# Capacity experts of a two-layer gated decoder: the expert loop written out, and the up weights' splits moved to the front of the down half

**Profile.** How to read it: one execution, slowest core, us unless ns; L and a number is a source line. 1 busy time by engine, 2 the same in 40 slices (tenths; PEclk the granted TensorE clock), 3 DMA queues, 4 the chain that set the end, 5 groups by cost and what they waited for, 6 DMA issues and landing times. The chain is left out here.

```text
span 872.9 us, 14710 instructions
## 1 busy us (share of the span) xinstructions
PE 642.1 (74%) x4856; PEld 477.7 (55%) x4856; DVE 512.1 (59%) x1634; ACT 419.6 (48%) x810; POOL 341.1 (39%) x474
## 2 busy tenths in 40 slices
PE   3988898299989899999034877988778530168894
PEld 3777785167867777787012444555445420056672
DVE  1477666656666656553025578777773448866552
ACT  1355431275676577665111656755556220066572
POOL 2233343476426524742111444534444220226552
PEclk9999999689999999999555879888988755579988
DMA  5253223265336425621111213321200121024452
GB/s 187 74 179 101 74 98 133 58 206 153 75 95 157 116 57 142 156 28 24 37 42 45 75 45 85 92 71 60 66 26 26 50 100 57 27 65 119 140 107 31
DMA packets 73871, 75.93 MB, mean 87 GB/s; under 512 B 8037, under 2 KB 66449, under 8 KB 73553
## 3 DMA queue, kind: packets, MB, share of 16 engines
q1 hardware_dynamic: 61217, 59.32, 21.5%
q0 software_dynamic: 10928, 15.57, 9.9%
q10 hardware_dynamic: 1664, 0.27, 0.2%
HBM read 52.20 MB, written 22.94 MB: 86 GB/s over the span
## 5 line engine op out<-in xcount | busy, mean ns | idle before, releaser
L1881 DVE CUSTOM_DVE_ANT_0 c_sn<-c_ps_s,k_mask 128x128 f32<-128x128 f32 (+1 forms) x256 | 75.8, 352 | 56.1 <-PE c_ps_s L2019 55.8
L1403 PE MATMUL b_ps_y<-e_w2h,b_hh 128*128 128x256 f16 x320 | 87.3, 273 | 0.2 <-DVE b_hl L1285 0.2
L1403 PE MATMUL b_ps_y<-e_w2h,b_hl 128*128 128x256 f16 x320 | 87.2, 273 | 0.0
L1403 PE MATMUL b_ps_y<-e_w2l,b_hh 128*128 128x256 f16 x320 | 87.2, 273 | 0.0
L1713 POOL TENSOR_SCALAR_AFFINE_SELECT c_pr<-c_pr 128x512 f32<-128x512 f32 x64 | 42.8, 670 | 113.5 <-ACT c_pr L1772 112.5
L1210 POOL DMA_INDIRECT res<-b_y,b_s_idx x40 | 67.4, 1684 | 38.3 <-ACT b_y L1249 28.8
L1285 DVE TENSOR_TENSOR b_hl<-b_h,b_hh 128x640 f16<-128x640 f32 x64 | 52.7, 825 | 46.2 <-ACT b_hh L1232 43.5
L1196 POOL DMA_INDIRECT e_xg<-rows,e_g_idx x35 | 39.4, 1126 | 89.2 <-DVE e_g_idx L1327 75.4
L2047 PE MATMUL c_ps_v<-c_pr,k_vx 128*64 128x256 f32 (+1 forms) x512 | 65.5, 384 | 5.1 <-POOL c_pr L1713 4.8
L1366 PE MATMUL b_ps_h<-b_xh,e_w1h 128*128 128x320 f16 x256 | 57.8, 308 | 9.4 <-ACT b_h L1227 8.4
L1772 ACT ACTIVATE c_pr<-c_ps_t 128x768 f32<-128x768 f32 x64 | 51.6, 807 | 16.0 <-PE c_ps_t L2033 15.9
(11 more groups left out here) (415 smaller groups left out, 1773.1 us busy)
## 6 DMA issues: line engine op xcount, KB each, us to landing
e_w<-in_L_ffn_W_dram SPq DMA_DIRECT2D x16, 1024.0 KB
d_w<-in_L_ffn_W_down_dram SPq DMA_DIRECT2D x8, 640.0 KB
k_ks<-kT SPq DMA_DIRECT2D x48, 64.0 KB, 2.7
c_qs<-q SPq DMA_DIRECT2D x48, 64.0 KB, 2.4
d_w<-in_L_ffn_W_up_dram SPq DMA_DIRECT2D x4, 682.0 KB
rows<-a_rows SPq DMA_DIRECT2D x8, 264.0 KB, 2.6
rows<-c_rows SPq DMA_DIRECT2D x8, 264.0 KB, 2.2
a_x_in<-in_x_dram SPq DMA_DIRECT2D x8, 256.0 KB, 3.0
```

The lines of the kernel that those rows point to most:

```text
L1403: last = pe.matmul(ps_y[(j + CT) % 2][:, 0:D], a, b[:, f, :], start=(f == 0 and k == 0), stop=(f == FC - 1 and k == 2))
L1881: dve.tensor_tensor_reduce(sn[r][:, a:b], ps_s[:, r, a:b], mask[:, a:b], -1.0, 3.0e38, ALU.add, ALU.min, mx[g % 2][:, q, r, j:j + 1]).then ...
```

**Old kernel.**

| | us |
|---|---|
| median of 3 runs (lowest, highest) | 878.27 (874.48, 882.12) |
| the profiled execution, its own time | 874.66 |
| its span in the trace | 872.9 |
| TensorE matmul busy, whole span | 642.1 (74%) |
| VectorE busy | 512.1 (59%) |
| ScalarE busy | 419.6 (48%) |
| GpSimd busy | 341.1 (39%) |

**Reference program.**

```python
x = x + tanh(g_xattn[0]) * L0_xattn(layernorm(x), ctx, ...)
x = x + tanh(g_ffn[0])   * L0_ffn(layernorm(x), ...)     # this stage
x = x + tanh(g_xattn[1]) * L1_xattn(layernorm(x), ctx, ...)
x = x + tanh(g_ffn[1])   * L1_ffn(layernorm(x), ...)

# L0_ffn: T = 2048 tokens, top 2 of E = 8 experts, cap = 640
for e in range(E):
    ...                                  # idx: the first 640 tokens that chose expert e
    x_e = x_flat[idx]
    y_e = gelu(x_e @ W1[e] + b1[e]) @ W2[e] + b2[e]
    ...                                  # w: this expert's share of the token's score
    y_flat = y_flat.at[idx].add(y_e * w[:, None])
    ...                                  # tokens over the cap fall to one shared ffn
```

**Patch.** The engine loop over experts 0 to 5 is replaced by a Python loop that writes all eight experts out, so that every address and every awaited value is a constant. In the down half, ScalarE makes the four high parts of the next expert's `w1` ahead of the first scaling, where it made one ahead of each of the first four; VectorE makes the four low parts ahead of the first eviction, where it made one ahead of each of the first four. The splits of `w2` stay where they were, one behind each of the first four tiles.

```diff
@@ def pipeline(step)
             def run(eng):
                 step(-1, 1, False, True, False)
-                with eng.Fori(0, E // 2 - 1) as i:
-                    step(i * 2, 0, True, True, True)
-                    step(i * 2 + 1, 1, True, True, True)
-                step(E - 2, 0, False, True, True)
-                step(E - 1, 1, False, False, True)
+                for e in range(E):
+                    step(e, e % 2, e + 2 < E, e + 1 < E, True)
             return run
...
@@ ScalarE, down half
+                if rows and products:
+                    act.wait_ge(s_w1, (e + 2) * 16)
+                    act.wait_ge(s_ph, (e + 1) * FC)
+                    for part in up:
+                        act.activation(part[1], part[0], ACT.Copy, scale=WS).then_inc(s_wh1, 1)
                 for j in range(CT):
-                    if rows and products and j < WP:
-                        if j == 0:
-                            act.wait_ge(s_w1, (e + 2) * 16)
-                            count(act, s_ph, (e + 1) * FC)
-                        act.activation(up[j][1], up[j][0], ACT.Copy, scale=WS).then_inc(s_wh1, 1)
                     if products:
                         act.wait_ge(s_yb, e * CT + j + 1)
...
@@ VectorE, down half
+                if rows and products:
+                    for k, part in enumerate(up):
+                        dve.wait_ge(s_wh1, (e + 1) * WP + k + 1)
+                        dve.scalar_tensor_tensor(out=part[2], in0=part[0], scalar=WS, in1=part[1], op0=ALU.mult,
+                                                 op1=ALU.subtract).then_inc(s_wl1, 1)
                 for j in range(CT):
-                    if rows and products and j < WP:
-                        dve.wait_ge(s_wh1, (e + 1) * WP + j + 1)
-                        dve.scalar_tensor_tensor(out=up[j][2], in0=up[j][0], scalar=WS, in1=up[j][1], op0=ALU.mult,
-                                                 op1=ALU.subtract).then_inc(s_wl1, 1)
                     if products:
                         dve.wait_ge(s_py, e * CT + j + 1)
```

More of the change, by code:

```diff
@@ L1107, in run @@
                 step(-1, 1, False, True, False)
-                with eng.Fori(0, E // 2 - 1) as i:
-                    step(i * 2, 0, True, True, True)
-                    step(i * 2 + 1, 1, True, True, True)
-                step(E - 2, 0, False, True, True)
-                step(E - 1, 1, False, False, True)
+                for e in range(E):
+                    step(e, e % 2, e + 2 < E, e + 1 < E, True)
             return run
         def count(eng, what, value):
-            if not isinstance(value, int) or value > 0:
+            if value > 0:
                 eng.wait_ge(what, value)
@@ L1134, in step @@
             def step(e, u, slots, rows, products):
-                if rows and not (isinstance(e, int) and e + 2 >= E):
+                if rows and e + 2 < E:
                     sp.wait_ge(s_wl1, (e + 2) * WP)
@@ L1139, in step @@
                     load_down(e + 2)
-                if isinstance(e, int) and e == -1:
+                if e == -1:
                     sp.dma_start(k["bq"][:], col(ins["L1_xattn_bq"])).then_inc(s_kld, 16)
@@ L1189, in step @@
             def step(e, u, slots, rows, products):
-                if slots or isinstance(e, int) and e == -1:
+                if slots or e == -1:
                     pool.wait_ge(s_gi, e + 3)
@@ L1199, in step @@
                             .then_inc(s_g[u], 16)
-                if isinstance(e, int) and e == -1:
+                if e == -1:
                     second_attention_fills()
-                if isinstance(e, int) and e == E - 2:
+                if e == E - 2:
                     second_attention_members()
@@ L1262, in of @@
             def of(table, e):
-                return table[:, e, :] if isinstance(e, int) else \
-                    table[:, bass.ds(e, 1), :].rearrange("p a b -> p (a b)")
+                return table[:, e, :]
             def step(e, u, slots, rows, products):
                 v = 1 - u
-                if isinstance(e, int) and e == E - 2:
+                if e == E - 2:
                     second_attention_members()
@@ L1294, in step @@
                     count(dve, s_y, e * CT)
-                    dve.tensor_copy(gate[v][:], xg[v][:, :, D + e + 1] if isinstance(e, int) else
-                                    xg[v][:, :, bass.ds(D + 1 + e, 1)].rearrange("p a b -> p (a b)"))\
-                        .then_inc(s_gate, 1)
+                    dve.tensor_copy(gate[v][:], xg[v][:, :, D + e + 1]).then_inc(s_gate, 1)
                     dve.tensor_copy(b1[v][:], of(b1T[:].rearrange("p (e c) -> p e c", e=E), e + 1))\
@@ L1324, in step @@
                         dve.wait_ge(s_who, e + 3)
-                        if not (isinstance(e, int) and e < 0):
+                        if e >= 0:
                             dve.wait_ge(s_g[u], (e - u) * (8 * CT) + 16 * CT)
```

**After the run.** The edit saved 0.75% of the run time.

| | before | changed |
|---|---|---|
| median of 16 runs (lowest, highest), us | 877.43 (873.23, 882.12) | 870.04 (867.00, 876.92) |
| the profiled execution's span, us | 872.9 | 869.5 |

The ratio is 0.9925, 95% interval 0.9902 to 0.9948: 6.6 us faster, between 4.6 and 8.6. (The two medians differ by 7.4 us, which lies inside that interval.) The forecast was 868 us, and it gave 0.60 to a gain of over 1% and 0.35 to a change within 1%; the measured gain stays within 1% over its whole interval.

What follows compares the result with a forecast made beforehand. TensorE was taken to set the pace in the eight capacity experts, about 29 us each, hardly stopping except at turns. Restarts 6.2 us plus order 4 us made 10.2 us off 878.3, or 868 us, between 862.5 and 875.

Steps and rivals of the forecast that it cites:

- the term of 4 us: At the experts' turns: up splits first make the last eviction timely; 4 of 5.4 us of TensorE's waits counted as gain.
- the first term: At the expert loop's two restarts: writing the loop out gives back 6.2 us.
- two restarts give back 2 x 3.1 = 6.2 us: Expert loop's restarts: written out, no engine jumps back, Gelu and Copy need no new table; 6.2 us gained.
- the first eviction moves back by an estimated 1.5 us, which the second bank covers: VectorE's down half: with up splits first, the first eviction comes an estimated 1.5 us later, covered by the second bank.
- the last one comes on time, and the waits at the turns go: End of down half: only a down split between evictions, last one on time; remaining waits, 5.4 us, can go, 4 counted.
- The strongest way to slower: Seven turns in straight code each meet a late instruction stream costing 3.1 us: 15.5 us more, 894; slower by over 1%: 0.05.

**Why the prediction was right in its range and wrong in one of its two terms.**

The prediction was a gain of 10.2 us, in two terms: 6.2 us from the loop's restarts and 4 us from the new order of the splits. Measured: 6.6 us, between 4.6 and 8.6. The time, 870.04 us, lies in the range of 862.5 to 875. That owes something to luck: the term of 4 us had the wrong sign, the range was wide enough to hold the first term alone, and the loop gave back more than was counted. The chance of 0.60 for a gain of over 1% stood on the wrong term; the gain was 0.75%.

In what follows, the up half of an expert runs from TensorE's first up product to its first down product, the down half from there to the next expert's first up product; the passage between the two, to the next expert, is the turn. The stretch is all of it, from expert 0's first up product to expert 7's first down product. These times come from one trace of each kernel.

**The main cause of the gain is the written-out loop.** With the loop written out and the old order kept, the kernel took 0.988 of the time before (0.9844 to 0.9917), and the stretch fell from 222.0 to 215.6 us. With the new order alone and the loop kept, the kernel got slower, 1.0041 of the time before (1.0014 to 1.0068), and the stretch was 225.6 us.

**Step "two restarts give back 2 x 3.1 = 6.2 us": right, a little short.** The up halves of experts 2 and 4 took 18.4 us and take 14.9, so 3.5 us each. The reason given, the table load that delays the first Gelu, was right but is only part of the price. At each pass of the loop ScalarE loaded the table of Gelu again, for 1.28 us, between the last scaling and the first Gelu that TensorE was waiting for; in straight code the trace shows a single load among the experts, in the up half of expert 0. With the loop written out and two table loads put back at these turns, the up halves took 18.0 and 16.3 us: 1.4 us for the load, and 1.7 us more where TensorE's granted clock fell behind the 2 us of idling (0.57 in the four microseconds after it, against 1.00 at the other). The prediction did not name this fall; it was in the 3.1 us that were read from the trace before, where the clock fell at both restarts (0.57 and 0.61). With the loop kept and the order changed it fell at one of the two, so a restart does not cost 3.5 us in every execution. The Trainium skill, "ScalarE activation tables: per-element evaluation and per-set limits", section "Table sets in the compiler and the runtime", says that the back end places table loads per block. The traces agree, with a load at 240.82 and 301.79 us in the loop and none there without it. The Trainium skill, "ScalarE: Activation LUTs", section "What ACT_TABLE_LOAD costs", gives about 1283 ns for the load and about 1380 ns for a drain with it. The first agrees with the 1.28 us here; the second does not show: the Gelu started 0.02 us after the load's end, and an up half grew by 1.4 us. Writing the loop out also has a small price: the one load that is left comes at 185.53 us, when expert 0's first products are done, where the loop had it at 178.76, while ScalarE was idle; TensorE waits 0.4 us for it, and expert 0's up half grew from 16.0 to 16.5 us.

**Not in the prediction: the loop costs at its other turns as well.** With the old order and no loop, the up halves of experts 1, 3 and 6 fell from 15.2 to 14.9 us. The first Gelu comes 3.15 us after TensorE's passage to the up products instead of 3.5. Three such turns are about 1 us. Whether that is the registers in the addresses and waits was not tried apart.

**Step "the first eviction moves back by an estimated 1.5 us, which the second bank covers": failed in its second half.** It moved back by 1.7 us (from 4.0 to 5.7 us behind the start of the down half). The second bank covers about 1.3 of these and not the rest: all seven down halves take 14.0 us, where six took 13.7 and the last 13.3, and the trace shows TensorE's weight load waiting seven times for an eviction, where it never did before. Over seven experts this is 2.3 us against the kernel that has the loop written out and the old order (98.2 against 95.9 us of down halves). With two of the four low parts moved behind the first eviction, that eviction started at 4.5 us and the down halves were back at 13.8 (the last at 13.3); but the up halves behind them grew to 16.0 us, and the kernel took 0.9984 of the time before (0.9951 to 1.0018).

**Step "the last one comes on time, and the waits at the turns go": failed, and this is the term of 4 us.** By the traces its true size is a loss of 2.2 us: with both edits the stretch is 217.8 us, with the loop alone written out 215.6. The runs of these two kernels lie too close to tell them apart, but the order alone, with the loop kept, cost 3.6 us of the kernel's time (1.2 to 6.0). At all six turns that have gathers in the down half before them, the last eviction did come earlier, 0.9 or 1.6 us after TensorE's passage instead of 2.3 (2.5 at one). But the Gelu did not follow: at five of the six it comes 3.1 to 3.2 us after the passage with either order (3.9 or 4.1 at the sixth), in the changed kernel behind an idle ScalarE. The lateness of eviction and Gelu was not in the queue of splits ahead of them but in the release from TensorE, the 1.86 us for which VectorE was idle ahead of the last eviction and whose cause the prediction could not see. With the loop alone written out, at the turn from expert 1 to 2, TensorE's last down product ended at 243.63 us, and the eviction that waits for it started at 245.78. With the gathers of experts 2 to 7 left out, and the rest as in the kernel with the old order and no loop (one run), the eviction came 0.4 us and the Gelu 1.9 us after the passage, TensorE's wait was gone at all six turns, and the stretch was 210.2 us. Moving the weight loads away from the turn did nothing (215.3 us). So the wait of each turn goes with the gathers that GpSimd issues in the down half before it, and neither order of the splits took it away. The wrong reading was to put down to the order an idle time of VectorE for which the trace named no work ahead of it (its releaser is "remote").

**The strongest way to slower, a late instruction stream at each turn in straight code (894 us): did not happen.** Experts 1 to 5 of the changed kernel have up halves of 14.9 us, none longer than in the loop; expert 6 has 15.6 us where it had 15.2. No turn comes near the 3.1 us more that this way needed.

**What stays open.** How the gathers hold up the release: neither the last eviction nor the first Gelu waits on them in the program. It may be their own transfers, or the five scatters of the expert, which GpSimd issues behind them: with the gathers the first scatter comes 1.1 us before TensorE's passage, without them 8.0 us before. No run parts the two. It is no fixed delay either, since with two low parts behind the first eviction and the same gathers the Gelu came 4.2 to 4.3 us after the passage. Why one of the six turns, that to expert 5 or 6, is worse than the others in three of the kernels with the loop written out (its up half is 0.6 to 0.9 us longer) is open too. Also open is the rest of the sum: the stretch accounts for 4.2 of the 6.6 us by one trace of each kernel, and these traces differ by as much where the code is the same (the stretch starts 3.5 us later in the changed kernel's, and what follows it is 2.6 us shorter).

**What to carry to other kernels.**

An engine loop whose body uses a table function can pay a table load per pass, as this one did, and the price is what the engine behind it loses: look whether TensorE idles through it, and whether its granted clock falls after. Before you reorder work to let an engine start earlier, read what ended its wait: if it had been idle before the instruction ("remote", or the producer long done), the work ahead of it was not what held it. And a reorder that delays the first eviction of a two-bank chain has to be priced against the two tiles that the banks hold; here the slack was about 1.3 us, and 1.7 were taken.

**What was not expected of the hardware.**

- Indirect gathers by GpSimd's queue, five of 128 rows in each down half, go with a late release of VectorE and ScalarE by TensorE at the end of that half: 2.3 and 3.15 us after TensorE's passage with them, 0.4 and 1.9 us without. Without them the scatters behind them come earlier as well.
- Two waits of TensorE of the same length, 2.02 and 2.00 us, were followed by a granted clock of 0.57 and of 1.00; with the order changed alone, one of 2.18 us was followed by no fall and one of 2.11 us by one. A fall cost 1.7 us in the one kernel (18.0 against 16.3 us for the up half) and 1.6 in the other (18.1 against 16.5).
